# 11x3 depthwise convolutions as 121x121 matrices on TensorE, and two quarters of the channels finished image by image beside the products

## The chip, the cores and the metric

The kernel runs on one core of a Trainium2 chip. The metric is the device time of one execution in microseconds (us). Three runs of the kernel before took 2743.91, 2746.21 and 2748.57 us; the median is 2746.21. Engines: TensorE (PE in the rows, PEld its weight loads), VectorE (DVE), ScalarE (ACT), GpSimd (POOL), SyncE (SP, which issues most transfers).

## The reference, cut to what matters

The input is 32 images of 128 channels, 32 x 32 pixels. A convolution block splits the channels into four quarters of 32, and an attention layer and a mixture of experts follow.

```python
x1, x2, x3, x4 = jnp.split(x, 4, axis=1)
xa1 = x1 * sigmoid(conv(relu(bn(conv(x1, pa_w1))), pa_w2))
xa2 = relu(bn(conv(x2, la_w, padding=(1, 1))))
xm = blurpool(maxpool3(x3))                     # 11 x 11 pixels
xh1 = conv(xm, mra_h1, padding=ph, groups=DS)   # 11x3 taps, per channel
xw1 = conv(xm, mra_v1, padding=pv, groups=DS)   # 3x11
xh2 = inv_h_tf(conv(h_tf(xm), mra_h2, ...))     # 11x3, sheared
xw2 = inv_v_tf(conv(v_tf(xm), mra_v2, ...))     # 3x11, sheared
gate = sigmoid(bn(xh1 + xw1 + xh2 + xw2))
xa3 = x3 * gate[:, :, ri][:, :, :, ci]          # each gate pixel covers 3 x 3
x4p, idx1 = maxpool2x2(x4)
xg = ga12(x4p, ...)                             # small convolutions, z
xa4 = maxunpool2x2(bn(xg), idx1)
x_att = concatenate([xa1, xa2, xa3, xa4], axis=1)
return x + conv(relu(bn(conv(x_att, mlp_w1))), mlp_w2)
```

bn needs the mean and variance over all images of what it is applied to, so each is a point at which everything before it must be complete.

## The kernel before

All data of the block lies in `res`, a tile of 128 channels x 32768 pixels (32 images of 1024); quarter k has partitions 32k to 32k+31. Work on the third and fourth quarters uses another layout: 4 groups of 8 images on 4 x 32 partitions (`xc`, `x4p`, `xm`, `mr`), so that all 128 lanes work.

The block runs in four stretches.

1. **Sums over the images, to about 222 us.** TensorE makes the first 1x1 product of quarter one and the 3x3 product of quarter two (`hidden1`, `la_image`); VectorE takes their statistics and the maxima of quarter three; GpSimd blurs those into `xm` (11 x 11 pixels a channel and image). VectorE also adds the four 33-tap kernels of the 11x3 convolutions into one table `wc` of 13 x 13 taps.
2. **Gating of quarter one.** `next_image(b, p)` on TensorE (L984) makes `hidden_image(b)` (L965, four records) and `conv2(b - 1, p)` (L970, four records). ScalarE follows with `relu1` (L735) and `gate1` (L741), GpSimd with `gated` (L1896), which multiplies the image in `res`. Beside it VectorE runs `depthwise` (L75): a loop over taps, one `scalar_tensor_tensor` each (L92), first two of the fourth quarter's branch (25 taps each), then the 11x3 convolutions: 81 taps of `wc` over `xm` into `mr`. SyncE clears the experts' slots in HBM (`slots_x`) with 81 stores of 288 KB.
3. **Quarters three, four and two.** After the statistics of `mr` and its sigmoid, VectorE multiplies the pixels of quarter three chunk by chunk (`gate3`, L1467: chunks of two images a group), runs the fourth quarter's attention branch with small products on TensorE between, normalises the result z, and writes it to the place of each maximum (`unpool`, L1519). SyncE loads each chunk into one of the two halves of `xc` and stores the result into `res`; a half is loaded again after its store has landed. ScalarE normalises quarter two (L778) in two runs of 16 images.
4. **Statistics of the MLP's hidden layer.** The product of `mlp1` (128 x 256) with all 64 chunks of 512 pixels is made once for its mean and variance alone: three of four chunks as split products (`three`, L922: high and low halves, the low ones subtracted by GpSimd, L1914), one of four in float32 (L1045), all read by `bn_stats` on VectorE (L1548). At `m_scale` the scales are ready, and the MLP runs again, for its values this time. Attention and experts follow.

Semaphores set all orders. Each engine runs its instructions in program order, also where it waits. `link` makes an engine wait for its own last result.

Of the kernel before, what the change touches and what calls it, by code (L numbers as in the profile page):

```python
# [77 lines left out]
def depthwise(eng, link, dst, src, taps, n, w_of, bias):  # L78
# [8 lines left out]
    for dy, dx in taps:  # L87
        if (dy, dx) == centre or max(abs(dy), abs(dx)) >= n:
# [8 lines left out]
MRA_R = 6  # L97
MRA_W = 2 * MRA_R + 1
MRA_TAPS = sorted({(a - 5, b - 1) for a in range(11) for b in range(3)}
                  | {(a - 1, b - 5) for a in range(3) for b in range(11)}  # L100
                  | {(a - 5, b - 1 - (a - 5)) for a in range(11) for b in range(3)}
                  | {(a - 1 - (b - 5), b - 5) for a in range(3) for b in range(11)})
# [5 lines left out]
def layouts(x, pa_w1, pa_w2, la_w, mra_h1, mra_v1, mra_h2, mra_v2, g_proj1_w, g_proj1_b, g_conv0_w, g_conv0_b,  # L108
# [25 lines left out]
    d["mra"] = groups(np.concatenate([mra_h1.reshape(DS, 33), mra_v1.reshape(DS, 33), mra_h2.reshape(DS, 33),  # L134
                                      mra_v2[..., ::-1].reshape(DS, 33)], 1))
# [43 lines left out]
def build(nc, d, out):  # L179
# [14 lines left out]
    with root:  # L194
# [15 lines left out]
        hsp_scope.close()  # L210
        pa1 = cs("pa1_sb", [DS, P])
        pa2 = cs("pa2_sb", [P, DS])
        la = cs("la_sb", [P, 3 * 64])
        mra = cs("mra_sb", [P, 132])
# [9 lines left out]
        xc = cs("xc", [P, 2, 2 * HW])  # L224
        x3 = cs("x3", [P, HW])
# [5 lines left out]
        mlp1_scope.close()  # L231
        h3 = cs("h3", [P, (H + 2) * XM])
# [8 lines left out]
        wc = cs("wc", [P, MRA_W * MRA_W])  # L241
# [3 lines left out]
        xap_scope.close()  # L245
        x2 = cs("x2", [P, 2, HW])
        x4p = cs("x4p", [P, BG * HP * HP])
        x4u = x2[:, :, :].rearrange("p k n -> p (k n)")
# [16 lines left out]
        sigw = x3[:, :]  # L265
        gc = scratch[:, 0:2 * XM * 33]
        bn_m = scratch[:, 0:12 * CHUNKS].rearrange("p (k n) -> p k n", k=2)
# [5 lines left out]
        blank = p3[:, 1, 0:4 * ROW]  # L273
# [8 lines left out]
        sd = cs("sd", [P, 6])  # L282
        xp_z = comb[:, :]
# [20 lines left out]
        z_stat, z_mean = sem("z_stat"), sem("z_mean")  # L304
        la_mv, la_mean = sem("la_mv"), sem("la_mean")
        mr_mv, mr_mean = sem("mr_mv"), sem("mr_mean")
        p3_ready, p3_free = sem("p3_ready"), sem("p3_free")
        xm_ready, mr_ready, gate_ready = sem("xm_ready"), sem("mr_ready"), sem("gate_ready")
        xa4_ready, xa4_st = sem("xa4_ready"), sem("xa4_st")
        xa3_ready, xa3_st = sem("xa3_ready"), sem("xa3_st")  # L310
# [4 lines left out]
        mlp1_ld, mlp1_hi, mlp1_lo, mlp2_ld = sem("mlp1_ld"), sem("mlp1_hi"), sem("mlp1_lo"), sem("mlp2_ld")  # L315
        mlp2_hi, mlp2_lo, hsp_hi, hsp_lo = sem("mlp2_hi"), sem("mlp2_lo"), sem("hsp_hi"), sem("hsp_lo")
        xap_hi, xap_lo = sem("xap_hi"), sem("xap_lo")
        ms_full, ms_free = sem("ms_full"), sem("ms_free")
# [92 lines left out]
        bn2_done, route_done = sem("bn2_done"), sem("route_done")  # L411
# [15 lines left out]
                   (mra, "mra"), (gm, "g_mats"), (gcol, "g_cols"), (sqm, "sq"), (sqb, "sq_b")]  # L427
        W_ALL = 16 * len(weights)

# [95 lines left out]
        def _(sp):  # L525
# [5 lines left out]
            def store_chunk(row0, n, q, done):  # L531
                for g in range(G):
                    b0 = BG * g + 2 * q
                    sp.dma_start(res[row0:row0 + DS, b0 * HW:(b0 + 2) * HW],
                                 xc[DS * g:DS * (g + 1), n % 2, :]).then_inc(done, 16)
# [27 lines left out]
            flat = slots_x.rearrange("(n p k) c -> n p (k c)", p=P, k=4)  # L563

            for n in range(4, 12):
                ch0 = 64 if n < 8 else 96
                if n == 4:
                    sp.wait_ge(pa_full, 4 + CHUNKS)
                elif n == 5:
                    sp.wait_ge(xc_free, 4)  # L570
                elif n < 10:
                    sp.wait_ge(xa3_st, 64 * (n - 5))
                else:
                    sp.wait_ge(xa4_st, 64 * (n - 9))
                load_chunk(ch0, n, n % 4)
                if n == 5:

                    sp.wait_ge(zero_set, 1)
                    with sp.Fori(0, rows // 4) as i:
                        sp.dma_start(flat[bass.ds(i, 1), :, :].rearrange("n p w -> p (n w)"), blank[:, :]).then_inc(zero_st, 16)  # L580
                    sp.wait_ge(mr_ready, 1)
                    sp.dma_start(mlp1[:, :], d["mlp1"]).then_inc(mlp1_ld, 16)
                if 5 <= n <= 8:
                    sp.wait_ge(xa3_ready, n - 4)
                    store_chunk(64, n - 1, (n - 1) % 4, xa3_st)
                if n >= 9:
                    sp.wait_ge(xa4_ready, n - 8)
                    store_chunk(96, n - 1, (n - 1) % 4, xa4_st)
            sp.wait_ge(xa4_ready, 4)
            store_chunk(96, 11, 3, xa4_st)  # L590

            sp.wait_ge(xa1_ready, 2 + B)
            sp.dma_start(mlp2[:, :], d["mlp2"]).then_inc(mlp2_ld, 16)
# [64 lines left out]
            sp.wait_ge(zero_st, 16 * (rows // 4))  # L658
# [5 lines left out]
        def _(act):  # L664
# [80 lines left out]

            relu1(0, 0, True)
            act.wait_ge(p3_free, 2 + BG - 1)
            with act.Fori(0, B // 2 - 3) as i:
                for p in range(2):
                    b = i * 2 + 1 + p  # L750
                    relu1(b, 1 - p)
                    gate1(b - 1, p)

            act.wait_ge(comb_full, 1)
            nc.scalar.activation(comb[:, :], bank(4), ACT.Identity, bias=gcol[:, 3:4]).then_inc(comb_ready, 1)
            for b in range(B - 5, B):
                relu1(b, b % 2)
                gate1(b - 1, (b - 1) % 2)
                if b == B - 4:
                    root(2)  # L760
                elif b == B - 3:
# [3 lines left out]
                elif b == B - 2:  # L765

                    act.wait_ge(sq_full, 1)
                    nc.scalar.activation(sig[:, :], ps[:, 4, 0:32], ACT.Sigmoid, bias=sqb[:, 0:1]).then_inc(sig_ready, 1)
            gate1(B - 1, 1)

            act.wait_ge(mlp1_ld, 16)
            copy(mlp1p[:, 0, :], mlp1[:, :]).then_inc(mlp1_hi, 1)


            def normalise2(first, images):
                with act.Fori(0, images) as i:
                    r2 = res[DS:2 * DS, bass.ds(i * HW + first * HW, HW)]
                    nc.scalar.activation(r2, r2, ACT.Relu, bias=la_sc[DS:2 * DS, 1:2], scale=la_sc[DS:2 * DS, 0:1]).then_inc(la_norm, 1)  # L778

            act.wait_ge(la_scale, 1)  # L780
            normalise2(0, B // 2)
            root(3)
            normalise2(B // 2, B // 2)

            act.wait_ge(xa1_ready, 2 + B)
            act.wait_ge(la_norm, B)
            act.wait_ge(xa4_st, 64 * 4)
            act.wait_ge(xa3_st, 64 * 4)

# [129 lines left out]
        def _(pe):  # L919
# [69 lines left out]
            with pe.Fori(0, B // 2 - 3) as i:  # L989
                for p in range(2):  # L990
                    next_image(i * 2 + 1 + p, p)
# [1031 lines left out]
```

## Time and profile before

| | us |
|---|---|
| median of the runs shown | 2746.21 |
| the profiled execution | 2745.98 |
| its span in the trace | 2744.2 |
| TensorE busy | 2379.5 (87%) |
| VectorE busy | 1917.3 (70%) |
| GpSimd busy | 1367.2 (50%) |
| ScalarE busy | 1207.3 (44%) |

All rows shown below come from this one execution. Times of day are microseconds from the start of the span. A row of a timeline merges neighbouring instructions of one kind: start, length, engine, line, operation, output<-inputs, count. An "idle" remark in brackets is the time that the engine waited before, and what ended it. A float32 product shows as two records, a transpose as one.

### The profile page before, as it was taken

How to read it: one execution, taken by the hardware profiler on the slowest of the kernel's cores; microseconds unless marked ns; L12 is line 12 of the kernel's file. 1: busy time of each engine (PE TensorE's matmuls, PEld its weight loads, DVE VectorE, ACT ScalarE, POOL GpSimd, SP SyncE). 2: the span in 40 equal slices, each digit the busy share in tenths (PEclk: the TensorE clock that was granted, in tenths of full speed). 3: DMA queues.
4: the chain of work that ended last, by engine and by line, in shares of the span. 5: the costliest groups of instructions: out<-in, count | busy, mean ns of one | idle time of the engine just before them, and what ended most of it. 6: DMA issues, size and time to landing. Idle time of an engine off the chain costs nothing. (4 is left out here: it accounts for less than half of the span.)

```text
span 2744.2 us, 53367 instructions
## 1 busy us (share of the span) xinstructions
PE 2379.5 (87%) x15666; PEld 2012.6 (73%) x15666; DVE 1917.3 (70%) x4067; ACT 1207.3 (44%) x1760; POOL 1367.2 (50%) x1211
## 2 busy tenths in 40 slices
PE   3778930989996999999999999999995999999945
PEld 0222210657774999999999999999995899999944
DVE  4898986876665676667666677667663688888843
ACT  3664533347771333333333333333331666666622
POOL 1775610646672444554445544455444466666720
PEclk9898955999997999999999999999997999999965
DMA  9441828002126000000000000000001455555458
GB/s 200 119 125 49 319 48 167 3 23 76 69 77 251 10 18 13 14 18 18 18 11 16 18 18 16 11 16 14 14 10 34 143 166 167 166 167 166 142 184 306
DMA packets 89037, 234.50 MB, mean 85 GB/s; under 512 B 20770, under 2 KB 21798, under 8 KB 87905
## 3 DMA queue, kind: packets, MB, share of 16 engines
q1 hardware_dynamic: 60896, 168.09, 20.2%
q10 hardware_dynamic: 10752, 33.04, 3.8%
q0 software_dynamic: 17280, 32.32, 3.3%
q14 instruction: 89, 0.72, 0.1%
q8 instruction: 20, 0.33, 0.0%
HBM read 135.26 MB, written 94.93 MB: 84 GB/s over the span
## 5 line engine op out<-in xcount | busy, mean ns | idle before, releaser
L847 ACT ACTIVATE pt<-ps 128x512 f32<-128x512 f32 x512 | 299.6, 596 | 483.5 <-PE ps L926 469.1
L1127 PE MATMUL ps<-va,pt 128*128 128x129 f32 x4096 | 498.1, 274 | 0.0
L1961 POOL DMA_INDIRECT slots_x<-xg,sslot x248 | 246.0, 992 | 489.0 <-DVE sslot L1710 367.3
L1127 PEld LDWEIGHTS ps<-va,pt 128*128 128x128 f32 x4096 | 480.7, 191 | 3.5
L1987 POOL DMA_INDIRECT y_tok<-ye,ids x284 | 284.4, 1002 | 188.9 <-DVE ye L1790 86.7
L1646 DVE TENSOR_REDUCE nmax<-ps 128x1 f32<-128x1024 f32 x256 | 305.7, 1215 | 14.6 <-PE ps L1138 11.8
L924 PE MATMUL ps<-qt,xt 128*128 128x256 f32 x1024 | 296.4, 289 | 1.5 <-DVE qt L1718 1.4
L926 PE MATMUL ps<-qt,xt 128*128 128x256 f32 x1024 | 289.1, 282 | 0.0
L925 PE MATMUL ps<-qt,xt 128*128 128x256 f32 x1024 | 289.1, 282 | 0.0
L898 ACT ACTIVATE hm<-ps,wr 128x512 f32<-128x512 f32 x284 | 193.6, 688 | 168.1 <-PE ps L926 167.9
L1238 PE MATMUL ps<-w_sb,hm 128*128 128x128 f32 x2272 | 265.2, 276 | 0.0
L1238 PEld LDWEIGHTS ps<-w_sb,hm 128*128 128x128 f32 x2272 | 259.3, 192 | 0.1
L1923 POOL TENSOR_TENSOR hsp<-hsr,hsp 128x1024 fp32r<-128x1024 f32 x64 | 158.5, 2478 | 89.3 <-ACT hsp L675 89.3
L924 PEld LDWEIGHTS ps<-qt,xt 128*128 128x128 f32 x1024 | 194.7, 190 | 8.6 <-issue 1.7
L925 PEld LDWEIGHTS ps<-qt,xt 128*128 128x128 f32 x1024 | 194.9, 190 | 6.9
L926 PEld LDWEIGHTS ps<-qt,xt 128*128 128x128 f32 x1024 | 194.9, 190 | 0.0
L924 PE MATMUL ps<-xap,mlp1p 128*128 128x512 f32 x224 | 100.8, 450 | 91.7 <-POOL xap L1914 65.8
L1138 PE MATMUL ps<-xt,qt 128*128 128x512 f32 x512 | 169.8, 433 | 3.2 <-DVE nmax L1646 1.8
L1631 DVE RECIPROCAL rden<-ps 128x1 f32<-128x1 f32 x256 | 42.8, 167 | 161.2 <-PE ps L1127 151.1
L924 PEld LDWEIGHTS ps<-xap,mlp1p 128*128 128x128 f32 x224 | 43.7, 195 | 118.8 <-issue 79.2
L924 PE MATMUL ps<-xet,w1p 128*128 128x512 f32 x284 | 119.5, 421 | 3.4 <-DVE xet L1772 3.4
L1914 POOL TENSOR_TENSOR xap<-res,xap 128x512 fp32r<-128x512 f32 x48 | 61.5, 1283 | 115.7 <-ACT xap L675 112.5
(331 smaller groups left out, 5455.6 us busy)
## 6 DMA issues: line engine op xcount, KB each, us to landing
wr<-in_w_rows SPq DMA_DIRECT2D x71, 578.0 KB, 3.7
slots_x<-p SPq DMA_DIRECT2D x81, 288.0 KB, 2.2
xe<-slots_x SPq DMA_DIRECT2D x71, 288.0 KB
xin<-in_x SPq DMA_DIRECT2D x32, 512.0 KB, 3.2
y_tok<-zeros SPq DMA_DIRECT2D x64, 256.0 KB, 2.1
hm<-y_tok SPq DMA_DIRECT2D x32, 512.0 KB, 4.7
out<-ot ACTq DMA_DIRECT2D x32, 512.0 KB, 4.7
xc<-in_x SPq DMA_DIRECT2D x48, 256.0 KB, 5.6
```

Of the source, the lines that this page charges most:

```text
L847: nc.scalar.activation(pt[:, qq % 2, 2 * kp:2 * kp + 2, :], ps[:, 4 + kp % 2, :].rearrange("p (k n) -> p k n", k=2), ACT.Exp).then_inc(exp ...
L898: nc.scalar.activation(hm[:, s, f, :], bank(2 + f), ACT.Relu, bias=wr[:, s, FF + f:FF + f + 1]).then_inc(hm_a, 1)
L924: mm(o, a(0), b(0), start=start, stop=False)
L925: mm(o, a(0), b(1), start=False, stop=False)
L926: return mm(o, a(1), b(0), start=False, stop=stop)
L1127: ins = mm(ps[:, 6 + q % 2, 0:C + 1], pt[:, q // 2 % 2, k, q % 2 * P:(q % 2 + 1) * P], va[:, k, :], start=(k == 0), stop=(k == TILES - 1))
L1138: ins = mm(t.at(step)[:, c * N512:(c + 1) * N512], qt[:, nxt, 0, j * P:(j + 1) * P], xt[:, nxt, 0, c * N512:(c + 1) * N512], start=True, s ...
L1238: ins = mm(ps[:, 6 + s, j * P:(j + 1) * P], hm[:, s, f, j * P:(j + 1) * P], w2[:, s, f * C:(f + 1) * C], start=(f == 0), stop=(f == FT - 1))
L1646: v.tensor_reduce(nmax[:, j:j + 1], t.at(step), AX.X, ALU.max, negate=True).then_inc(t.sems(step)[1], 1)
L1923: g.tensor_tensor(hsp[:, p, half, 1, :], hsr[:, half, :], f32(hsp[:, p, half, 0, :]), ALU.subtract).then_inc(hsp_lo, 1)
L1961: g.indirect_dma_start(slots_x, bass.IndirectOffsetOnAxis(sslot[:, k:k + 1], 0), rows_of(b)[:, k, :], None, bounds_check=SLOTS - 1, oob_is ...
L1987: g.indirect_dma_start(y_tok, bass.IndirectOffsetOnAxis(ids[:, s, j:j + 1], 0), ye[:, s, j * C:(j + 1) * C], None, bounds_check=B * HW - 1 ...
```

## The change

The 11x3 convolutions. The host lays out, for each channel and each of the four kernels, a 121 x 121 matrix that maps the 11 x 11 pixels of an image to the convolved ones. TensorE transposes `xm` (8 transposes), VectorE copies the result to `xmt` (121 pixels on partitions), and after each of images 1 to 8 of the gating loop TensorE multiplies 4 channels x 4 kernels, accumulating the four kernels, with 32 columns (the images). Eight transposes bring the result back to `mr`. The matrices come in eight loads of 121 x 7744 bytes through the two halves of `xc`, a half loaded again when its products are done (`taps_free`).

The gating loop is written out image by image. The fourth quarter's small products, the statistics of `mr` and z and the two later square roots are put between its images, and ScalarE normalises each image of quarter two in it (`normalise2`).

The third quarter is loaded once into `res`, and the gate `mr` is spread to the 32 partitions of quarter three (`gate3`, for all 32 images). The fourth quarter gets masks of its maxima first (`mask`, stored into `res`), and the normalised z, brought to 16 x 16 pixels, goes to `v4`.

The statistics pass. The mean and variance of the hidden layer come from the Gram matrix of x_att: for each chunk four transposes, a copy by ScalarE into `gx`, with a column of ones beside it, and four products of 128 x 129 that accumulate in one bank. In front of each image's transposes, ScalarE widens its gate (`widen`), GpSimd multiplies rows 0 and 1 of each three of quarter three, VectorE row 2 and the masks of quarter four. The split products, GpSimd's subtractions and `bn_stats` of this pass go.

The slot clear has 108 stores of 216 KB, in three parts of 36, from a tile of its own.

```diff
@@ TensorE, gating loop
-            with pe.Fori(0, B // 2 - 3) as i:
-                for p in range(2):
-                    next_image(i * 2 + 1 + p, p)
...
+            def mra_channels(n):
+                pe.wait_ge(taps_ld[n % 2], 16 * (n // 2 + 1))
+                for c in range(MRA_CH):
+                    ch = n * MRA_CH + c
+                    o = ps[0:XM * XM, 6 + ch // 16, ch % 16 * 32:ch % 16 * 32 + 32].rearrange("p (b g) -> p b g", g=G)
+                    for k in range(4):
+                        at = (k * MRA_CH + c) * XM * XM
+                        ins = mm(o, taps[:, n % 2, at:at + XM * XM], xmt.rearrange("p b (g c) -> p b g c", g=G)[:, :, :, ch],
+                                 start=(k == 0), stop=(k == 3))
+                ins.then_inc(taps_free, 1)
...
+            for b in range(1, B):
+                next_image(b, (b - 1) % 2)
+                if b <= DS // MRA_CH:
+                    if b == 1:
+                        pe.wait_ge(mra_ready, XM_TURNED)
+                    mra_channels(b - 1)
+                elif b == 9:
+                    pe.wait_ge(a_ready, 1)
...
@@ TensorE, statistics pass
+            def chunk_in(n, s):
+                if n % 2 == 0:
+                    pe.wait_ge(xa3_ready, n // 2 + 1)
+                    pe.wait_ge(xa4_ready, n // 2 + 1)
+                pe.wait_ge(gx_ready, n + 1)
+                for t in range(4):
+                    ins = nc.tensor.transpose(bank(s)[:, t * P:(t + 1) * P], res[:, n * N512 + t * P:n * N512 + (t + 1) * P], ident)
+                ins.then_inc(gt_full, 1)
+            def products(n, s, first=False, last=False):
+                pe.wait_ge(gx_ready, n + 5)
+                for t in range(4):
+                    ins = mm(ps[:, 4, 0:C + 1], gx[:, s, t, 0:C], gx[:, s, t, :], start=first and t == 0, stop=last and t == 3)
+                ins.then_inc(gx_free, 1)
...
+            for n in range(CHUNKS + 3):
+                if n >= 3:
+                    products(n - 3, (n - 3) % 4, first=n == 3, last=n == CHUNKS + 2)
+                if n < CHUNKS:
+                    chunk_in(n, n % 4)
@@ ScalarE
+            for b in range(1, B):
                 relu1(b, b % 2)
                 gate1(b - 1, (b - 1) % 2)
+                normalise2(b - 1)
...
+            act.wait_ge(part_ld, GATE3_IN)
+            for b in range(2):
+                widen(b, b)
+            act.wait_ge(part_ld, V4_IN)
+            with act.Fori(0, B // 2 - 1) as i:
+                for p in range(2):
+                    tile_copies(i, p)
+                    widen(i * 2 + p + 2, p)
@@ VectorE
-            depthwise(v, link, mr[:, :], xm[:, :], MRA_TAPS, XM,
-                      lambda t: wc[:, (t[0] + MRA_R) * MRA_W + t[1] + MRA_R:(t[0] + MRA_R) * MRA_W + t[1] + MRA_R + 1], None)
...
+            dve.wait_ge(part_ld, V4_IN)
+            dve.wait_ge(pg_full, 1 + B)
+            v.memset(gx[:, :, :, C:C + 1], 1.0).then_inc(gx_ones, 1)
+            with dve.Fori(0, B // 2) as i:
+                link.loop(i, 2)
+                for p in range(2):
...
+                    dve.wait_ge(wide3_ready, b + 1)
+                    link.alone()
+                    img = res[2 * DS:3 * DS, bass.ts(b, HW)]
+                    tt(third(img, 2), third(img, 2), gates(p, 2), ALU.mult)
+                    for u in range(2):
+                        ins = tt(o[:, :, u, :, :], o[:, :, u, :, :], val, ALU.mult)
+                    ins.then_inc(xa4_ready, 1)
@@ GpSimd
+            def gated3(b, p):
+                wait_at_least(pool, xa3_ready, b)
+                pool.wait_ge(wide3_ready, b + 1)
+                link.alone()
+                img = res[2 * DS:3 * DS, bass.ds(b * HW, HW)]
+                link(g.tensor_tensor(third(img, 0), third(img, 0), gates(p, 0), ALU.mult))
+                g.tensor_tensor(third(img, 1), third(img, 1), gates(p, 1), ALU.mult).then_inc(xa3_ready, 1)
@@ SyncE
+            for n in range(DS // MRA_CH):
+                if n >= 2:
+                    sp.wait_ge(taps_free, n - 1)
+                sp.dma_start(taps[:, n % 2, :], d["mra"][n, :, :]).then_inc(taps_ld[n % 2], 16)
...
+            sp.wait_ge(zero_set, 1)
+            clear(0, rows // 9)
+            for n in range(2):
+                sp.wait_ge(mask_ready, n + 1)
+                store_masks(n)
+            sp.wait_ge(mask_st, 64 * 2)
+            for n in range(2, 4):
+                load_chunk(96, n, n)
+            clear(rows // 9, rows // 9)
+            for n in range(2, 4):
+                sp.wait_ge(mask_ready, n + 1)
+                store_masks(n)
...
-            pool.wait_ge(route_done, 1)
+            pool.wait_ge(where_ready, 1)
```

## Rows read from the trace of the kernel before

**Rows 1.** Busy times by stage: window, length, busy (count) per engine, clock, DMA.
```profile
222.00:268.00 46.00, 46.00 (x97) 14.20 (x96) 43.75 (x59) 23.75 (x23) 21.81 (x9) 0.94 0.00 0
268.00:341.00 73.00, 70.35 (x162) 20.42 (x161) 71.48 (x44) 41.85 (x38) 49.44 (x19) 1.00 0.86 328
341.00:375.00 34.00, 0.00 (x0) 0.00 (x0) 32.54 (x39) 0.00 (x0) 1.81 (x1) 0.50 0.00 0
397.00:478.00 81.00, 8.41 (x22) 4.99 (x22) 52.65 (x86) 38.13 (x35) 2.46 (x1) 0.51 0.81 169
```
**Rows 2.** Timeline of VectorE: start, length.
```profile
268.53 106.22 DVE L92 SCALAR_TENSOR_TENSOR mr<-xm,wc,mr 128x240 f32<-128x240 f32 x80
```
**Rows 3.** Timeline at both ends of the statistics pass.
```profile
482.20 1.67 ACT L675 ACTIVATE xap<-res 128x512 fp32r x3 [38.89 <-DMA res<-xc]
582.93 3.81 DVE L1551 BATCH_NORM_AGGREGATE mv<-scratch 128x2 f32<-128x384 f32 x2
588.50 1.15 ACT L675 ACTIVATE xap<-res 128x512 fp32r<-128x512 f32 x2 [1.32 <-DVE mlp_scale L1288]
```
**Rows 4.** Timeline: warm-up, one image of the loop, normalisation, a table load.
```profile
223.04 6.47 PE L981 MATMUL ps<-consts_sb 128*128 128x384 f32 x12
251.90 1.98 PE L968 MATMUL ps<-res,pa_sb 32*128 x4
253.81 1.91 PE L973 MATMUL ps<-x,pa_sb 128*32 128x512 f32 x4
255.75 1.01 ACT L744 ACTIVATE x<-ps 32x1024 f32<-32x1024 f32 x1 [0.63 <-PE ps L973]
397.22 18.22 ACT L778 ACTIVATE res<-res,la_sc  x16
415.46 1.28 ACT L725 ACT_TABLE_LOAD   x1
```
**Rows 5.** Groups by line, TensorE, whole span: busy us, mean ns, idle.
```profile
L1127 PE MATMUL ps<-va,pt 128*128 128x129 f32 x4096 | 498.1, 274 | 0.0
L1180 PE MATMUL ps<-gw_sb,xgt 128*128 128x8 f32 x512 | 60.9, 255 | 1.2 <-ACT xgt L675 1.2
L1103 PE MATMUL ps<-consts_sb,xg 128*128 128x128 f32 x248 | 32.1, 272 | 0.0
```
**Rows 6.** Timeline: SyncE's transfers, and VectorE after a chunk's load.
```profile
268.11 62.24 SPq L580 DMA_DIRECT2D slots_x<-p  x81
449.21 1.73 SPq L528 DMA_DIRECT2D xc<-in_x  x4
456.39 0.69 DVE L1523 TENSOR_TENSOR scratch<-xc,x4p 128x512 f32<-128x512 f32 x1 [5.61 <-DMA xc<-in_x]
463.07 14.88 SPq L534 DMA_DIRECT2D res<-xc  x8
```
**Rows 7.** Timeline: a VectorE product beside a GpSimd product and alone.
```profile
386.25 2.34 POOL L1900 TENSOR_TENSOR res<-res,x 32x1024 f32 x1 [43.44 <-ACT x L744]
387.68 1.93 DVE L1478 TENSOR_TENSOR xc<-xc,scratch 128x960 f32<-128x960 f32 x1
408.95 1.16 DVE L1478 TENSOR_TENSOR xc<-xc,scratch 128x960 f32<-128x960 f32 x1
```
**Rows 8.** Groups by line, 160 to 680 us, and one ScalarE evacuation.
```profile
L1524 DVE TENSOR_TENSOR xc<-scratch,x 128x512 f32<-128x512 f32 x12 | 8.3, 692 | 0.4
L1846 POOL TENSOR_TENSOR h<-h,p 128x352 f32<-128x352 f32 x3 | 3.1, 1036 | 0.2
218.59 0.69 ACT L720 ACTIVATE ha<-ps,gcol_sb 128x512 f32<-128x512 f32 x1 [13.25 <-PE ps L962]
```
**Rows 9.** Busy times in two stretches further on, columns as in rows 1.
```profile
600.00:900.00 300.00, 260.28 (x1288) 204.80 (x1287) 185.84 (x220) 184.68 (x209) 173.10 (x81) 0.93 0.31 110
2660.00:2680.00 20.00, 11.81 (x48) 9.40 (x48) 7.35 (x6) 6.18 (x7) 0.00 (x0) 0.50 0.94 320
```

More of the change, by code:

```diff
@@ L93, in depthwise @@
                                       ALU.mult, ALU.add))
[L97 to L102, printed above, removed]
+MRA_CH = 4
 GA_TAPS5 = [(a - 2, b - 2) for a in range(5) for b in range(5)]
@@ L562, in _ @@
             rows = (SLOTS + BLOCK) // P
[L563 to L588, printed above, removed]
@@ L592, in _ @@
+            sp.wait_ge(sigb_full, 1)
+            sp.dma_start(mlp1[:, :], d["mlp1"]).then_inc(mlp_ld, 16)
+            sp.wait_ge(v4_ready, 1)
+            sp.wait_ge(p2_full, 1)
+            sp.wait_ge(part_ld, GATE3_IN)
+            for g in range(G):
+                sp.dma_start(v4[3 * DS:4 * DS, g * BG * HP * HP:(g + 1) * BG * HP * HP], x4p[DS * g:DS * (g + 1), :]).then_inc(part_ld, 16)
+            clear(2 * (rows // 9), rows // 3 - 2 * (rows // 9))
             sp.wait_ge(xa1_ready, 2 + B)
-            sp.dma_start(mlp2[:, :], d["mlp2"]).then_inc(mlp2_ld, 16)
+            sp.wait_ge(mlp_ld, 16)
@@ L595, in _ @@
+            sp.dma_start(mlp2[:, :], d["mlp2"]).then_inc(mlp_ld, 16)
             sp.wait_ge(m_scale, 1)
@@ L769, in _ @@
             gate1(B - 1, 1)
[L771 to L788, printed above, removed]
-            with act.Fori(0, CHUNKS // 4) as i:
-                for s in range(3):
-                    act.wait_ge(ms_full, i * 8 + 2 * s + 2)
-                    act.sem_inc(act_chain, 1)
-                    copy(xap[:, s, 0, :], res[:, bass.ds(i * (4 * N512) + s * N512, N512)]).then_inc(xap_hi, 1)
@@ new lines, in _ @@
+            pe.wait_ge(gram_ready, 1)
+            mm(ps[:, 5, 0:MLP], gram[:, 0:C], mlp1[:, :], start=True, stop=True).then_inc(prod_full, 1)
+            for half in range(2):
+                mm(ps[:, 6, half:half + 1], mlp1[:, half * P:(half + 1) * P], gram[:, C:C + 1], start=True, stop=True)
+            pe.wait_ge(prod_ready, 1)
+            for half in range(2):
+                ins = mm(ps[:, 6, 2 + half:3 + half], prod[:, half * P:(half + 1) * P], gx[:, 0, 0, C:C + 1], start=True, stop=True)
@@ L1545, in _ @@
[L1545 to L1551 removed]
+            quarters = quads(x4p[:, :], BG * HQ, HQ)
+            link(unpool(quarters, quarters, xp[:, :].rearrange("p (a w) -> p a w", a=BG * HQ), zv, BG * HQ))
@@ new lines, in _ @@
+            link.leave(B // 2)
+            dve.wait_ge(gx_free, 4 + CHUNKS)
+            ts_(gram[:, :], ps[:, 4, 0:C + 1], 1.0 / (B * HW), None, ALU.mult).then_inc(gram_ready, 1)
+            dve.wait_ge(prod_full, 1)
+            tt(prod[:, :], ps[:, 5, 0:MLP], mlp1[:, :], ALU.mult).then_inc(prod_ready, 1)
+            dve.wait_ge(m_full, 1)
+            link(v.tensor_copy(mv[:, 4:6, 0], ps[:, 6, 0:2]))
+            link(tt(mv[:, 4:6, 1], mv[:, 4:6, 0], mv[:, 4:6, 0], ALU.mult))
+            link(tt(mv[:, 4:6, 1], ps[:, 6, 2:4], mv[:, 4:6, 1], ALU.subtract))
@@ L1736, in _ @@
             all_turns(dve, turn, link, 72)
-            dve.sem_inc(route_done, 1)
             dve.sem_inc(carry_ready, 1)
@@ L1906, in _ @@
             link.leave(B // 2)
-            with pool.Fori(0, CHUNKS // 4) as i:
-                link.loop(i, 3)
-                for s in range(3):
-                    n = i * 4 + s
-                    pool.wait_ge(xap_hi, i * 3 + s + 1)
-                    link.alone()
-                    g.tensor_tensor(xap[:, s, 1, :], res[:, bass.ts(n, N512)], f32(xap[:, s, 0, :]), ALU.subtract).then_inc(xap_lo, 1)
-            link.leave(CHUNKS // 4)
+            def gated3(b, p):
[5 more added lines that the diff above has]
+                g.tensor_tensor(third(img, 1), third(img, 1), gates(p, 1), ALU.mult).then_inc(xa3_ready, 1)
+            pool.wait_ge(part_ld, X3_IN)
+            pool.wait_ge(xa1_ready, 2 + B)
+            with pool.Fori(0, B // 2) as i:
+                link.loop(i, 4)
+                for p in range(2):
+                    gated3(i * 2 + p, p)
+            link.leave(B // 2)
             with pool.Fori(0, B // 2) as i:
```

361 lines of the change are left out of this document (204 added, 157 removed).

## The prediction

> **What bounds the kernel now.** I read the table by stage first. From 222 to 341 us TensorE is busy all the time at the full clock, with the gating of the first quarter; from 341 to 375 it stands still, VectorE alone works, and from 397 to 478 TensorE has 8 us of work in 81 [rows 1]. The VectorE timeline says with what: 80 tap operations of the 11x3 convolutions (L92) hold it from 268.5 to 374.8 [rows 2]; then the gate of the third quarter and the unpooling of the fourth run there. The ScalarE timeline shows who waits: its first copy for the statistics pass starts at 482.2, after 38.9 us of waiting which the last store of a quarter ends. The pass is over at 588.5, where ScalarE, released by the MLP's scales, starts on the MLP itself [rows 3]. What follows 588.5 (the MLP, attention, experts) is not edited. So the change is worth what it moves the 588.5, and nothing else. The profiled execution took 2745.98 us, its span 2744.2; the median of the three runs shown is 2746.21, so I add and subtract on 2746.0.
>
> **Gating loop, its start and pace.** The loop is now one straight run of images 1 to 31. Ahead of it TensorE gets eight transposes of the blurred quarter. The warm-up products end at 223.04 + 6.47 = 229.5 [rows 4]; a transpose of 128 columns costs 32.1 / 248 = 0.13 [rows 5]; the loop starts at 230.6. VectorE's small convolutions of the fourth quarter now queue behind the copy of these transposes, some 9 us later than before; TensorE asks for them only at image 9, near 295, and they took some 44 us [rows 1], so this costs nothing. An image costs TensorE 1.98 + 1.91, overlapping, 3.74 from one to the next [rows 4]. ScalarE was busy 41.85 of 73 us [rows 1], 2.15 an image; the normalisation of the second quarter adds 18.22 / 16 = 1.14 [rows 4]. That makes 3.3, some 3.5 with the gaps: it fits, with about 0.2 to spare, so TensorE stays the bound, and 36 us of normalisation leave the stretch after the loop for nothing. Without that cover they would cost 36.
>
> **The 121x121 matrices.** 32 channels x 4 matrices = 128 products, 16 after each of images 1 to 8. Each goes as two records, and with 32 columns the weight load decides. The nearest row has 128x128 weights and 8 columns: 60.9 / 512 = 0.119 a record [rows 5]. 32 x 0.119 = 3.8 a group, 30.5 in all; the bounds are 29, if 121 columns load in 121 / 128 of the time, and 61, if the clock falls to 1.2 GHz. Images 1 to 8 then end at 230.6 + 8 x (3.74 + 3.8) = 291. In exchange the 106 us of taps on VectorE go.
>
> Each group needs 937 KB of matrices, 7.5 MB in all, on SP's queue. A group of four loads, 1 MB, issued from 449.2, let VectorE go on at 456.4 [rows 6]; so a load takes about 7 us, and between the freeing of a buffer and its next use lie 3.8 + 3.74 + 3.74 = 11.3. I take nothing; if a load takes 14, it costs 3 x 8 = 24.
>
> **Images 9 to 31.** 23 x 3.74 = 86. TensorE's inserted products: two 512-column ones for comb, one each for cw and p2 (4 x 2 records of about 0.5, from the 1.98 for four [rows 4]), 4; 8 + 8 transposed blocks in the two-record form at 0.12, 3.8; eight transposes 1; small ones 0.7; together 9.5. ScalarE takes two square roots in the loop, each with a table load of 1.28 there and back [rows 4]: 5 us that its 0.2 an image doesn't hide. 291 + 86 + 9.5 + 5 = 391.5, and the last product, sigmoid and gating 1.9 + 1.0 [rows 4] + 2.4 [rows 7]: 397.
>
> **The fourth quarter's chain, beside it.** Here VectorE shares time with GpSimd. A lone product of 960 elements takes 1.16; with a GpSimd operation from 386.25 to 388.59 the same one, begun at 387.68, ends at 389.61, 1.02 after it: it stood still [rows 7]. In bulk: 39 taps take 32.5 us without GpSimd, and the 40 mirror-image ones some 70 beside 49.4 us of GpSimd [rows 1]; so a microsecond of GpSimd costs VectorE about 36 / 49.4 = 0.72. (The Trainium skill, "SBUF — State Buffer", Terms, has the two engines take a shared port pair exclusively for a whole instruction; by that the cost would be 1.0, the pass below 3.9 an image and the time 2695. The bulk row is below that, and I take the row.) In the loop GpSimd is busy 49.4 / 73 = 0.68 of the time, so VectorE runs at about half speed. Mask 0 and 1 (8 operations of 0.69 [rows 8] each, so 11 to 12 us) fit between images 10 and 18. The z statistics come at image 22, 355; masks 2 and 3 end at 355 + 1 + 16 x 1.45 = 379; nine unpooling steps, two scalings and the root's rest 16: 396. On SP's queue stand the taps, the third quarter, the chunks, then 36 of the 108 clears (81 took 62 us [rows 6], so some 25) between the stores of masks 1 and 2; the clears are over by about 380, the two last stores issue over 6.2 and land 7 later [rows 6], 393 to 395, then the gate maps, then v4, 4 x 0.78 to issue and some 3 to 5 to land: 404. That is 7 us after the loop; bounds 397 (all hidden) and 415 (one more queue length behind a clear).
>
> **The pass over all images.** Removed: 48 chunks of split products, 128 statistics, 48 GpSimd subtractions; it ran 482.2 to 588.5, 106 us. Added, per image:
> TensorE: 8 transposes at 0.13 and 8 Gram products of two records at 498.1 / 4096 = 0.122 [rows 5], 1.04 + 1.95 = 3.0.
> ScalarE: two copies of 512 at 0.69 [rows 8] and the widened gate, about 0.5: 2.0 with gaps.
> VectorE: two products of 512 at 0.69 and one of 320, 0.49 on the line through 512 and 960 [rows 7, 8]: 1.96 with gaps.
> GpSimd: two of 352 elements at 1.04 [rows 8]: 2.08, plus gaps; they stand on its queue behind the last gating of the first quarter, which the loop's end counts already.
> With the port: 1.96 + 0.72 x 2.08 = 3.46 for one image's gating, G. The gate map has two buffers. Image b+2 is widened only after image b was gated, transposed and copied: transposes 0.52 and latency 0.2, the older products 0.98, transposes 0.52, copy 0.69, widening 0.5, and hand-overs 0.3: L = 3.7. Two images per G + L: 3.58 each, so neither TensorE (3.0) nor VectorE (3.46) alone but the round trip decides, narrowly. 32 x 3.58 = 115. Bounds: 96 (TensorE) and 32 x 4.0 = 128 (nothing overlaps on the port).
> Behind the last image: two transposes, copy and the last products 5, then the scaled Gram matrix, two small rounds through TensorE and VectorE and the scales, 4.5 (nearest: from the aggregates at 582.9 to the scales, 5.6 [rows 3]). I count 9.5, between 8 and 13.
>
> **Sum.** 404 + 115 + 9.5 = 528.5 against 588.5: 60 less, 2686 us. Six small additions ahead of the very first products go too, the third part of the clears lies beside the pass, and where_ready instead of route_done is a later value on the same engine, reached before GpSimd's next wait ends: nothing for each.
>
> **Rivals.**
> TensorE sets the pass: the port costs less on 32 partitions with strided rows. 96 instead of 115: 2667, to 2655 with the chain hidden. For it: G and 3.0 are near each other.
> Late: loads of matrices behind use (24), or nothing overlapping on the port (13), or the chain at 415 (11): 2705 to 2735. For it: every queue here is longer than before and SP's order is fixed.
> The clock, on the other side: the pass runs at 1.2 GHz. A third of its TensorE time is transposes, and the last stage of this kernel, transposes alone at 11.8 busy in 20 us, was granted 0.50 [rows 9]. Then an image takes 6.0, 32 x 6.0 = 192, 77 more: 2763, slower. It decides from 60 / 77, four fifths of the pass at the lower clock. Against it: MLP stretches of mixed work at 260 of 300 us busy were granted 0.93 [rows 9], and at half the clock TensorE would have no gap left. (The Trainium skill, "TensorE: Matmul & The Clock Gate", Part 4: PE-mode transpose, says that transposes do not count as busy as other products do; by that rule alone this rival would hold. The rows show it only for transposes alone.)
>
> **How the numbers follow.** Forecast (2672 to 2705) 0.50; TensorE-bound 0.18; late 0.20; clock 0.08; the gains cancelled to nothing by some of these together 0.04. The range leaves out the clock, the cancelling and the thinnest edges: 2654 to 2732. A measurement of this kernel tells 0.2%, 5.5 us, from no change. Faster 0.88, same 0.04, slower 0.08.
>
> **What would show it.** Right: no L92 taps on mr; TensorE busy from 230 to 391 with groups of about 3.8; the first widened gate near 400; images 3.6 apart; the MLP's scales near 528. Wrong: TensorE waiting on the matrices' DMA in images 2 to 8; groups of 7 us; a clock of 0.5 in the pass; images 3.0 or over 4 apart; a wait for v4 far beyond 404; or the MLP after it starting otherwise than before.

## The result and the profile after

The changed kernel takes 2722.36 us (median of 5 runs, 2716.9 to 2727.06) against 2746.21 (5 runs, 2743.56 to 2748.57): a ratio of 0.9913, 95% interval 0.9900 to 0.9925. It is faster, by 24 us or 0.9%; 60 us were forecast. The profiled execution took 2726.38 us, its span is 2724.6.

The table by stage of the kernel after, in the windows of [rows 1] (window, length, busy time and count of PE, PEld, DVE, ACT, POOL, then granted clock, DMA share, GB/s):

```profile
222.00:268.00 46.00, 45.22 (x147) 25.58 (x147) 33.10 (x63) 15.33 (x16) 8.80 (x7) 0.65 0.18 43
268.00:341.00 73.00, 73.00 (x209) 39.91 (x208) 1.29 (x2) 18.76 (x17) 11.69 (x5) 0.52 0.58 123
341.00:375.00 34.00, 33.56 (x104) 12.79 (x102) 21.91 (x31) 27.34 (x26) 17.02 (x7) 1.00 0.81 268
397.00:478.00 81.00, 63.31 (x257) 31.78 (x258) 62.47 (x66) 55.50 (x63) 48.82 (x30) 0.89 0.87 266
```

The taps are gone from VectorE (71.48 of 73 us busy before, 1.29 now), and the dead stretch 341 to 375 is filled. But from 268 to 341 TensorE, busy all 73 us, was granted 0.52, that is nearly always the lower of its two levels (1.2 GHz). Before, it had 1.00 there, busy 70.35 us, nearly all of it with products of 512 columns.

The same place in the timeline of the kernel after: the warm-up, then groups of 16 products (L1053), each behind the two products of an image (L1024, L1029):

```profile
226.60 6.58 PE L1037 MATMUL ps<-consts_sb 128*128 128x384 f32 x12
238.54 3.74 PE L1053 MATMUL ps<-scratch,xc 121*121 121x32 f32 x32
242.20 3.78 PE L1024 MATMUL ps<-res,pa_sb 32*128 32x512 f32 x4
249.07 4.01 PE L1053 MATMUL ps<-scratch,xc 121*121 121x32 f32 x32
274.17 6.71 PE L1053 MATMUL ps<-scratch,xc 121*121 121x32 f32 x32
280.81 3.78 PE L1024 MATMUL ps<-res,pa_sb 32*128 32x512 f32 x4
284.52 3.62 PE L1029 MATMUL ps<-x,pa_sb 128*32 128x512 f32 x4
329.77 3.94 PE L1053 MATMUL ps<-scratch,xc 121*121 121x32 f32 x32
333.64 3.50 PE L1024 MATMUL ps<-res,pa_sb 32*128 32x512 f32 x4
342.60 1.98 PE L1024 MATMUL ps<-res,pa_sb 32*128 32x512 f32 x4
```

The first group takes 3.74 us, as forecast. The next image is already at half speed (3.78 instead of the 1.98 of [rows 4]), and so is every image up to the one behind the last group (333.64). The second group (4.01) and the eighth (3.94) run at nearly full speed once more; groups three to seven take 6.71 each, 13.9 us together with an image of 7.2, where 7.5 were counted. The runs do not say why those two groups were spared. No line has an idle remark: nothing is waited for. The image at 342.60 has its 1.98 again.

The rest of the way, in the timeline of the kernel after:

```profile
443.18 3.07 SPq L632 DMA_DIRECT2D v<-x4p  x4
450.92 0.48 DVE L1638 TENSOR_TENSOR res<-res,wide 32x320 f32 x1 [0.31 <-issue]
552.80 2.55 DVE L1640 TENSOR_TENSOR res<-res,v  x2
564.66 1.15 ACT L719 ACTIVATE xap<-res 128x512 fp32r<-128x512 f32 x2 [1.33 <-DVE mlp_scale L1391]
```

The scales come at 564.66 where [rows 3] had 588.50: 23.8 us earlier; in this execution 4.2 us of that are lost again behind them. In the groups of the pass, 460 to 520 us (count, busy, mean ns of one, idle before and what ended it), VectorE's 512-element product takes 1.27 us instead of the 0.69 of [rows 8]. VectorE waits for the widened gate alone; GpSimd waits for it too, and its second product for its first:

```profile
L1640 DVE TENSOR_TENSOR res<-res,v x37 | 45.7, 1273 | 0.3
L1638 DVE TENSOR_TENSOR res<-res,wide 32x320 f32 x19 | 10.4, 548 | 5.0 <-ACT wide L719 4.3 <-issue 0.2
L2013 POOL TENSOR_TENSOR res<-res,wide 32x352 f32 x19 | 22.1, 1166 | 16.7 <-ACT wide L719 16.7
L2014 POOL TENSOR_TENSOR res<-res,wide 32x352 f32 x18 | 19.3, 1072 | 3.3 <-POOL res L2013 3.3
```

Milestones of the profiled execution beside the forecast's:

| step | forecast, us | measured | difference |
|---|---|---|---|
| loop's first image starts | 230.6 | 234.8 | +4.2 |
| images 1 to 8 with the groups | 60.4 | 98.9 | +38.5 |
| images 9 to 31, last gating | 106 | 111.2 | +5.2 |
| to the landing of v4 | 7 | 5.7 | -1.3 |
| pass, to the last gate | 115 | 104.8 | -10.2 |
| behind it, to the scales | 9.5 | 9.3 | -0.2 |
| the rest of the kernel | 2155.7 | 2159.9 | +4.2 |

The differences add up to 40.4: 2686 + 40.4 = 2726.4, the profiled run. The first and the last row lie mostly or wholly in the spread between executions. The warm-up started at 223.76 to 226.96 in the twelve runs below, whose work up to there is that of the changed kernel; the 223.04 of [rows 4] comes from one execution, so a microsecond or two may belong to the change. Another 0.8 of the first row is the eight transposes, 1.85 us where 1.0 was counted. The rest of the kernel, which no experiment edits, took 2152.4 to 2162.3 us in the twelve runs, with the 2155.7 of before among these.

### The profile page after: what moved, and what is told of

Read it like the earlier page. It is cut to its first block and busy times, and to the rows that moved or that the text cites. A ratio compares the mean times of both kernels' runs of the same rounds, so it can differ in the third digit from the quotient of the medians.

```text
span 2724.6 us, 54364 instructions
## 1 busy us (share of the span) xinstructions
PE 2451.8 (90%) x16364; PEld 2083.0 (76%) x16364; DVE 1819.7 (67%) x3927; ACT 1237.6 (45%) x1810; POOL 1380.5 (51%) x1227
## 5 line engine op out<-in xcount | busy, mean ns | idle before, releaser
L980 PE MATMUL ps<-xet,w1p 128*128 128x512 f32 x284 | 119.2, 420 | 3.4 <-DVE xet L1871 3.4
L1367 PE MATMUL ps<-consts_sb,hm 128*128 128x128 f32 x256 | 57.8, 406 | 65.1 <-DVE hm L1921 65.1
L982 PE MATMUL ps<-xet,w1p 128*128 128x512 f32 x284 | 113.2, 399 | 0.0
L981 PE MATMUL ps<-xet,w1p 128*128 128x512 f32 x284 | 112.4, 396 | 0.0
```

The costliest lines, as they stand in the source:

```text
L980: mm(o, a(0), b(0), start=start, stop=False)
L981: mm(o, a(0), b(1), start=False, stop=False)
L982: return mm(o, a(1), b(0), start=False, stop=stop)
```

## Experiments

Two questions: why the clock fell in images 2 to 8, and what sets the pass. Every edit is made on the changed kernel; "images 1 to 8" end where the next image starts behind the eighth group (333.6 in the changed kernel). Most experiments are one run each. In the four runs that share the changed kernel's loop word for word these images take 98.9, 95.6, 98.9 and 95.6 us, so a few microseconds between two runs tell nothing.

**One product in place of 16.** Theory A: the clock fell because of the groups, products with a long weight load and few streamed columns. Theory B: something else in that stretch.

```diff
-                for c in range(MRA_CH):
-                    ...
-                    for k in range(4):
-                        ins = mm(o, taps[...], xmt...[:, :, :, ch], start=(k == 0), stop=(k == 3))
+                o = ps[0:XM * XM, 6 + n // 4, n % 4 * P:(n % 4 + 1) * P]
+                mm(o, taps[:, n % 2, 0:XM * XM], xmt[:, n, :], start=True, stop=True)
```

> This kernel leaves out 120 of the 128 products with the 121x121 matrices: each group of 16 products (32 columns each) becomes one product of 128 columns; all matrices are still loaded, all waits stay. Theory A (the granted clock fell because the groups are products with a long weight load and few columns): the clock stays at 1.00 from 235 to 345, an image takes about 4, or 4.4 to 5 where the loads of the matrices (915 KB at the 208 GB/s of that stretch, 4.4 us) set the pace; images 1 to 8 end near 275 instead of 333.6, the loop near 385, the pass starts between 395 and 412, and the run takes 2675 to 2690. Theory B (the clock fell for something else in this stretch: the transfers of the matrices, the image's own products on 32 partitions, the written-out loop): the clock is again near 0.5 from 242 to 330, an image takes about 7, and images 1 to 8 end near 295.

Measured: 2669.41 us, some 6 below the range, and images 1 to 8 end at 277.7 (333.6 in the changed kernel). Its timeline:

```profile
248.09 1.90 PE L1029 MATMUL ps<-x,pa_sb 128*32 128x512 f32 x4
251.51 0.48 PE L1049 MATMUL ps<-scratch,xc 121*121 121x128 f32 x2 [1.51 <-DMA xc<-in_mra]
251.92 1.98 PE L1024 MATMUL ps<-res,pa_sb 32*128 32x512 f32 x4
253.82 3.56 PE L1029 MATMUL ps<-x,pa_sb 128*32 128x512 f32 x4
277.70 3.78 PE L1024 MATMUL ps<-res,pa_sb 32*128 32x512 f32 x4
```

Most images have their 3.8 us, but TensorE now waits 6 us in all for the matrices, and shortly behind such waits products ran at half speed (3.56 instead of 1.90). From 260 to 300 us it was granted 0.83, neither the 1.00 of theory A nor the 0.5 of theory B. The images, the written-out loop and the transfers alone don't give the lasting 0.50; but as work went too, this run doesn't say what in the groups does.

**The same products, more columns.** Each product streams its 32 columns two or four times into PSUM; the weight loads stay the same 128.

```diff
-  o = ps[0:XM * XM, 6 + ch // 16, ch % 16 * 32:ch % 16 * 32 + 32]
+  o = ps[0:XM * XM, 5 + ch // 11, ch % 11 * 32:ch % 11 * 32 + 128]
-  mm(o, taps[...], xmt...[:, :, :, ch], ...)
+  mm(o, taps[...], turned.broadcast_to([XM * XM, 4, BG, G]), ...)
```

> The same 128 products with the same weight loads, but each product streams its 32 columns four times (128 columns into PSUM, of which the first 32 are kept). Theory A: the weight load still sets the group's time at full clock (512 columns in two records take 0.94 us, so 128 take 0.12 a record, as long as the weight load), the clock stays near 1.00, a group takes 3.8 to 4.2 and images 1 to 8 end at 295 to 300 instead of 333.6; the run takes 2683 to 2692, 1.2% below the changed kernel. Theory B (the weight loads themselves, or TensorE's work as such, bring the clock down): the clock stays near 0.5, a group takes 6.7 to 7.7, images 1 to 8 end at 334 to 342 and the run takes 2722 to 2732.

> As the run with 128 columns, but with 64 streamed columns a product. Theory A: something between, the clock of 242 to 330 between 0.55 and 1.00, the group between 3.8 and 6.7 us. Theory B: as the changed kernel, clock 0.5 and groups of 6.7 us.

Measured: 2715.26 us with 128 columns (ratio to the kernel before 0.9884, interval 0.9868 to 0.9901), 2691.42 with 64. A group in the timeline of the run with 128 columns:

```profile
249.86 7.24 PE L1054 MATMUL ps<-scratch,xc 121*121 121x128 f32 x32
257.02 1.98 PE L1024 MATMUL ps<-res,pa_sb 32*128 32x512 f32 x4
```

and with 64, with one of its few slow products:

```profile
251.68 3.37 PE L1029 MATMUL ps<-x,pa_sb 128*32 128x512 f32 x4
262.65 3.82 PE L1054 MATMUL ps<-scratch,xc 121*121 121x64 f32 x32
```

From 260 to 300 us, in the changed kernel, with 128 columns and with 64:

```profile
260.00:300.00 40.00, 40.00 (x119) 24.65 (x119) 7.47 (x15) 10.37 (x9) 7.02 (x3) 0.50 0.28 66
260.00:300.00 40.00, 40.00 (x139) 25.76 (x138) 8.14 (x16) 12.87 (x12) 9.31 (x4) 0.92 0.35 85
260.00:300.00 40.00, 40.00 (x200) 23.50 (x199) 9.55 (x21) 17.29 (x15) 11.88 (x5) 0.91 0.68 147
```

The clock is up in both (0.92 and 0.91 in place of 0.50), against theory B. The surprise is the group of 128: 7.24 us at the full clock, 0.226 a record, where [rows 5] have 0.122 for 129 columns. Theory A's 3.8 to 4.2 missed, and the time with it: 2715 lies in neither theory's range.

**Columns side by side.** In the changed kernel a product's 32 columns lie 128 bytes apart. VectorE's copy can lay them out by channel; first without, then with the fourfold columns.

```diff
-  xmt = scratch[0:XM * XM, :].rearrange("p (b q) -> p b q", b=BG)
+  xmt = scratch[0:XM * XM, :].rearrange("p (c b g) -> p c b g", c=DS, b=BG)
-  mm(o, taps[...], xmt...[:, :, :, ch], ...)
+  mm(o, taps[...], xmt[:, ch, :, :], ...)
```

> The changed kernel's 128 products with 32 columns each, but VectorE's copy lays the turned quarter out by channel, so that a product reads 32 columns that lie side by side (in the changed kernel they are 128 bytes apart). Theory A (few columns for each weight load bring the granted clock down): as the changed kernel, clock near 0.5 from 250 to 330, groups of 6.7 us, images 1 to 8 end at 328 to 334, the run takes 2717 to 2727. Theory C (it is the columns 128 bytes apart): the clock stays near 1.00, groups of 3.8, images 1 to 8 end near 297 and the run takes 2683 to 2692.

> As the run above, with each product streaming its 32 columns four times over, side by side (128 columns). With the columns 128 bytes apart such a group took 7.24 us at full clock. If that was the distance of the columns: 0.12 a record, groups of 3.8 to 4.0, clock 1.00 without the records at half clock that the runs with 64 and 128 columns still had about every 24 us, images 1 to 8 end at 296 to 298, and the run takes 2682 to 2690. If beyond 64 columns the weight load and the columns add up, whatever their distance: groups of about 7.2 and 2712 to 2718.

Measured: 2720.0 us and 2684.84. From 260 to 300 us, with 32 columns:

```profile
260.00:300.00 40.00, 40.00 (x113) 23.12 (x113) 6.05 (x12) 8.69 (x9) 6.55 (x3) 0.50 0.30 71
```

and with 128:

```profile
260.00:300.00 40.00, 40.00 (x207) 23.88 (x206) 12.76 (x23) 19.54 (x18) 12.91 (x6) 1.00 0.75 161
```

and a group of the latter in its timeline:

```profile
267.87 3.76 PE L1054 MATMUL ps<-scratch,xc 121*121 121x128 f32 x32
293.84 1.98 PE L1024 MATMUL ps<-res,pa_sb 32*128 32x512 f32 x4
```

This pair settles it. Laying the columns side by side changes nothing by itself: 0.50, groups of 6.71, and 95.6 us for images 1 to 8, as in two of the four runs named above. So theory C falls as the cause of the clock. With four times the columns, the same weight loads and the same engine busy for the same share, TensorE gets 1.00 and does 207 records in place of 113. What it is about the columns that brings the clock back, the runs do not show. A group of 128 columns costs 3.76, as much as one of 32 at the full clock (3.74): the extra columns cost nothing. What these groups share is the weights; that loading them sets the 3.7 is the reading that fits, not one that a run isolates. Images 1 to 8 end at 293.8, 2 us ahead of the range, and take 59.4 us (60.4 in the forecast). The scales come at 521.8, 42.9 us earlier than in the changed kernel; the run is 37.5 us below it. The 7.24 of the run before was the distance of the columns. (The Trainium skill, "SBUF — State Buffer", Door 1: The DMA port swizzle, has lines of 16 bytes and a penalty for each access that crosses to a new one; the two runs agree, 0.226 a record against 0.117.)

**What sets the pass.** The prediction had two terms, G for the gating on the shared port and L for the round trip of the two gate buffers. First GpSimd's two products cut to one row:

```diff
-  g.tensor_tensor(third(img, 1), third(img, 1), gates(p, 1), ALU.mult)
+  g.tensor_tensor(third(img, 1)[:, 0:1, :], third(img, 1)[:, 0:1, :], gates(p, 1)[:, 0:1, :], ALU.mult)
```

> GpSimd's two products per image of the third quarter in the pass work on one row in place of 11 (this leaves most of two thirds of the third quarter's gating out); everything else stays. The prediction put the pass at G + L per two images, G = 1.96 of VectorE + 0.72 x 2.08 for the port. If the port is in the bound: VectorE's products fall from 1.25 to about 0.65, and the pass goes from 3.3 to TensorE's 2.9 to 3.0 an image, some 95 us from the first gate to the last product instead of 109; the run takes 2708 to 2714. If the round trip of the two gate buffers or TensorE alone sets 3.3: VectorE's products get shorter, and the pass stays at 3.2 to 3.3 an image, the run at 2718 to 2726.

Measured: 2702.91 us. From the first to the last gate 86.1 us, 2.69 an image (104.4 and 3.26 in the changed kernel). Groups of this run, 455 to 485 us:

```profile
L1640 DVE TENSOR_TENSOR res<-res,v x22 | 14.8, 712 | 0.2
L1131 PE MATMUL ps<-gx 128*128 128x129 f32 x176 | 23.3, 274 | 0.0
L1124 PE MATMUL ps<-consts_sb,res 128*128 128x128 f32 x92 | 14.1, 276 | 0.0
```

VectorE's product is back at 0.71, and TensorE has no idle time. So the port was in the bound, and TensorE's own limit is 2.69, not 3.0: 268 records in 30 us are 0.112 each, where 0.122 and 0.13 were counted. That, and a loop that began 2.9 us earlier and took 3.2 us less without an edit, put the run below its range.

Then VectorE gates the whole third quarter:

```diff
-  tt(third(img, 2), third(img, 2), gates(p, 2), ALU.mult)
+  for u in range(3):
+      ins = tt(third(img, u), third(img, u), gates(p, u), ALU.mult)
+  ins.then_inc(xa3_ready, 1)
-  with pool.Fori(0, B // 2) as i:
-      ...
```

> In the pass VectorE takes all three thirds of the third quarter, GpSimd none. With GpSimd's part cut to one row VectorE's 512-element product went from 1.27 to 0.71 us. If the two engines together lose more on the shared port than GpSimd takes off VectorE: VectorE needs 2 x 0.65 + 0.48 + 2 x 0.52 = 2.8 an image with nothing beside it, TensorE 2.67; the pass falls from 3.26 to 2.9 to 3.1 an image and the run takes 2708 to 2718. If the slow products of VectorE have another cause (the 32 partitions, the strides, the image in use by TensorE): they stay near 1.25, with two more of about 1.1 an image takes 4.5 to 4.9, and the run 2760 to 2775.

Measured: 2719.06 us, 101.1 us from first to last gate, 3.16 an image. That is just above the first range. Its timeline says why:

```profile
480.82 1.36 DVE L1639 TENSOR_TENSOR res<-res,wide 32x352 f32 x3 [0.77 <-ACT wide L719]
482.21 1.29 DVE L1642 TENSOR_TENSOR res<-res,v  x2
```

VectorE's work is 1.36 + 1.29 = 2.65 an image, less than the 2.8 expected, but it stands before every second image for the widened gate. Alone, it does three thirds and the fourth quarter's products in about the time in which the two engines did them together. That is the round trip; so next the gate is widened ahead of the copies, with GpSimd back at work:

```diff
-  tile_copies(i, p)
   widen(i * 2 + p + 2, p)
+  tile_copies(i, p)
```

> In the pass ScalarE widens the gate of image b+2 ahead of the two copies of image b instead of behind them, so that the gate buffer is filled as soon as image b is gated, and not after its transposes. If the round trip of the two gate buffers (L of the prediction) is in the 3.26 us of an image: VectorE's own work, 36.45 of 40 us busy or 2.97 an image, becomes the bound, an image takes 3.0 to 3.1, the pass from the first gate to the last product is 5 to 8 us shorter than the 109 of the changed kernel, and the run takes 2713 to 2720. If it is not: 3.26 stays, and the run takes 2718 to 2726.

Measured: 2713.91 us, 97.0 us from first to last gate, 3.03 an image, as expected. In the table of 455 to 485 us VectorE is now busy 29.55 of 30:

```profile
455.00:485.00 30.00, 27.18 (x237) 26.20 (x236) 29.55 (x30) 16.80 (x30) 21.20 (x20) 1.00 0.41 153
```

So both terms were in the 3.26: without the wait of L it is 3.03, and that is VectorE slowed beside GpSimd. The pass is 7.5 us shorter; another 5.7 us of the gain are an earlier start and a shorter loop, which the edit does not touch.

**Adding the matrices on VectorE.** The four matrices of a channel work on the same input, so VectorE can add them, and a group has 4 products.

```diff
+  for w in (2 * MRA_CH * XM * XM, MRA_CH * XM * XM):
+      link(tt(taps[:, n % 2, 0:w], taps[:, n % 2, 0:w], taps[:, n % 2, w:2 * w], ALU.add))
```

> VectorE adds the four matrices of each channel before TensorE uses them (two additions a group, of 968 and 484 elements, 1.8 us alone and up to 2.8 beside GpSimd), so a group has 4 products in place of 16. Theory A: a group takes 0.95 us, the clock stays near 1.00 (a fifth of an image's time in products of few columns), an image with its group 4.8; the loads of the matrices (4.4 us each) and the additions just keep up, images 1 to 8 end at 275 to 290, the pass starts at 390 to 408 and the run takes 2664 to 2680. The rival: VectorE, with 16 to 22 us of additions between its small convolutions, becomes late, TensorE waits on it in the groups and at image 9, and the run takes 2680 to 2700.

Measured: 2678.45 us, inside theory A's range; but images 1 to 8 end at 291.5, behind the 290, and with the rival's waits. Its timeline at the fourth group:

```profile
251.20 1.90 PE L1030 MATMUL ps<-x,pa_sb 128*32 128x512 f32 x4
259.78 1.83 PE L1052 MATMUL ps<-scratch,xc 121*121 121x32 f32 x8 [6.68 <-DVEq L1530]
261.55 3.78 PE L1025 MATMUL ps<-res,pa_sb 32*128 32x512 f32 x4
```

TensorE stands 6.68 us for an addition, and comes back at half speed for the next two images. With the additions placed anew and the columns fourfold and side by side:

> The additions on VectorE once more, each now put where its matrices land by the run before, and the 4 products of a group read 32 columns side by side four times over. If the waits of 6.7 us for a late addition, and the low clock behind them, were the loss of the run with additions: groups of 0.95, images 1 to 8 end at 274 to 283 in place of 298, and the run takes 2660 to 2672. If the loads of the matrices hold the pace (7.7 us from the freeing of a buffer to the end of its load, in two buffers): an image takes 5.3 to 5.8, images 1 to 8 end at 277 to 284, with TensorE waiting on VectorE; if that brings the clock down again: 290 to 300 and 2675 to 2685.

Measured: 2677.47 us, images 1 to 8 end at 291.7: the third case, with the waits spread out but not gone, up to this one:

```profile
289.74 2.06 PE L1052 MATMUL ps<-scratch,xc 121*121 121x128 f32 x8 [5.49 <-DVEq L1530]
291.73 3.78 PE L1025 MATMUL ps<-res,pa_sb 32*128 32x512 f32 x4
```

A quarter of the products, and images 1 to 8 take 58.0 us, against 59.4 with 128 products of 128 columns. Its scales come at 523.2, there at 521.8; the 7 us between the two runs' times lie behind the scales (2152.4 here, 2161.2 there), in the spread named above.

**Together.** Fourfold columns side by side, the whole third quarter on VectorE, the gate widened first and released by the third quarter alone; and the same pass with the additions.

> The 128 products with 128 columns side by side (2685 alone), VectorE gating the whole third quarter, and the gate widened ahead of the copies, freed by the third quarter's gating alone. VectorE's five products sum to 2 x 0.684 + 2 x 0.513 + 0.476 = 2.87 an image in the run with VectorE alone, TensorE's work to 2.67: an image takes 2.9 to 3.0 instead of 3.26, 8 to 12 us in all, and the run takes 2671 to 2678, 2.5 to 2.8% below the kernel before. If the round trip was not what held the run with VectorE alone: 3.15 an image stays, and the run takes 2680 to 2683.

> The run with the additions placed anew together with the pass of the run above: 8 to 12 us less than the former, so 2650 to 2664 if its clock stays up, 2665 to 2675 if not.

Measured: 2660.12 us (2656.78 to 2663.89, ratio to the kernel before 0.9690, interval 0.9677 to 0.9703) and 2662.38 (ratio 0.9694, 0.9681 to 0.9707). The first is 62 us below the changed kernel. Its pass, in the table of 410 to 480 us:

```profile
410.00:480.00 70.00, 69.38 (x610) 69.01 (x609) 68.37 (x130) 44.03 (x78) 0.00 (x0) 0.97 0.25 91
```

TensorE is the bound now, 86.7 us from first to last gate, 2.71 an image, with VectorE close behind. That is below the 2.9 expected, and the run 11 us below its range, as VectorE's five products were summed from mean durations, 2.87, and neighbouring ones overlap: 1.36 + 1.29 = 2.65 in the timeline above. The additions bring nothing more: 2662.38 is within 3 us of the first, at the edge of the range for a clock that stays up, though TensorE was granted 0.74 from 260 to 300 us.

## Why the prediction was wrong

The sign and the mechanism of the gain held, the size did not. Point by point:

- **Matrices (the step that failed).** "32 x 0.119 = 3.8 a group, 30.5 in all; the bounds are 29 ... and 61, if the clock falls to 1.2 GHz." The price of a group at the full clock was right (3.74). What was taken for granted is that it stays there. The row behind 0.119 is of products with 8 columns further on in the kernel, and the prediction did not look at what stands around it. In the kernel before, such a group is 1.85 us long (its row stands below) and comes once in some 38 us, among products mostly of 128 to 512 columns, at a granted clock of 1.00 from 925 to 929 us. In images 1 to 8 of the changed kernel groups of few columns are half of the work. The upper bound was too narrow as well: a lower clock does not slow the groups alone but the images between them (13.9 us for both), so images 1 to 8 took 98.9, more than 8 x 3.74 + 61 = 91. The pair of runs with columns side by side shows the cause. The fourfold columns gave back all of the 38.5 us lost there (images 1 to 8 in 59.4).

```profile
925.58 1.85 PE L1180 MATMUL ps<-gw_sb,xgt 128*128 128x8 f32 x16
```

- **The rival with the clock stood in the wrong stage.** It was set in the pass, because of its transposes. There the clock was 1.00 from 460 on, with a third of the records transposes. (The rule of the Trainium skill, "TensorE: Matmul & The Clock Gate", Part 4: PE-mode transpose, that transposes do not count as busy the same way, did not decide here.) The row that the rival rested on has TensorE idle for 8 of 20 us besides. In the loop, where nothing idles, only the bound of 61 asked about the clock, and no rival did.
- **Loads of the matrices.** Free, as forecast: no product of the changed kernel waits for them. At half speed there was time to spare, but none waits at the full clock either, with 128 columns side by side and 7.4 us an image. With one product a group they are late by 6 us.
- **Images 9 to 31.** 5 us over. The first of them, still at half speed, is 3.2 of it (7.0 us in place of 3.8).
- **The fourth quarter's chain.** 5.7 us behind the loop, 7 forecast.
- **The pass.** 10 us less than forecast. TensorE's records are 0.112 and not 0.122 to 0.13, and the port costs less: two 512-element products take 2.55 us beside GpSimd and 1.29 alone, 1.26 for 2.24 us of GpSimd, 0.56 a microsecond where 0.72 was counted. At the start of the pass, where the engines do not meet, the products of one image take 0.48 and 1.29 on VectorE and 0.86 and 0.85 on GpSimd, 3.5 one after another; side by side all four lie within 3.0 (482.86 to 485.89). (The Trainium skill, "SBUF — State Buffer", SBUF: two separate sides, calls the port pair an exclusive lock; by that alone the four would take the 3.5. The measured 3.0 decides.) That a round trip and the port together set the pace held: each run that took one away made the pass shorter, and TensorE sets it with both gone.
- **What follows the scales** changed nothing that can be told from the spread of the runs.

The forecast's own "wrong" signs named "groups of 7 us". They came, and the range up to 2732 holds the time. That is luck: 2722 lies in the 2705 to 2735 of the rival "late", but none of its three causes came (no load was late, the engines overlapped, the chain took 5.7), and without the 10 us that the pass was over-counted by the time would have been at the range's edge.

## What to carry to other kernels

When dense work is interleaved with products of few columns, price both at both clock levels: the lower one is paid by the neighbours too, though the engine shows 100% busy and no wait. A product whose time does not change with its columns has room for more of them, and filling it can be worth as much as cutting the products to a quarter: repeated columns, side by side, brought the scales 42.9 us forward, the additions 41.5 to 42.5. When two engines share a port, compare with the faster one alone before splitting the work.

## What the runs showed of the hardware

- TensorE busy 40 of 40 us was granted 0.50 with 121x121 weights and 32 columns a product between the images, and 1.00 with the same weights and 128 columns side by side.
- Columns 128 bytes apart took 0.226 us a record at 128 columns and 0.12 at 64; side by side 0.117 at 128.
- Behind waits of 1.5 to 6.7 us among images 1 to 8 TensorE ran at half speed, at once or a few products later (3.78 instead of 1.98 behind 6.68, 3.56 instead of 1.90 behind 1.51). Single slow products came without a wait as well, with 64 columns (3.37) and with 128 spaced ones (3.28).
- GpSimd's two thirds in the pass bought nothing: 3.03 an image with it, 2.71 without, once the gate was widened early. (The second run also released the gate earlier; as VectorE was busy 29.55 of 30 us in the first, that had little to give.)
